# Gated cross-attention, one core: the context and gate products of two batches as seven block products instead of eight

### Which function is being tuned?

```
# x (32, 128, 512) f32, memory (32, 128, 256) f32, W_mem (512, 256), W_gate (512, 1024)
memory_proj = einsum('bme,de->bmd', memory, W_mem)
scores = einsum('bnd,bmd->bnm', x, memory_proj) / sqrt(512)
attn = softmax(scores, axis=-1)
memory_context = einsum('bnm,bmd->bnd', attn, memory_proj)
gate = sigmoid(einsum('bnf,df->bnd', concat([x, memory_context], -1), W_gate) + b_gate)
fused = x + gate * memory_context
out = fused * rsqrt(mean(fused ** 2, -1) + 1e-6) * norm_w
```

### What was edited?

Two batches 2j and 2j+1 of a group form a pair. Their a tiles (two halves of 128 columns of e each) against [wt | wa] are a 2x2 by 2x2 block product: eight block products before, each three matmuls, and seven after, by a Strassen scheme in Winograd's form. The combined weights (tc, four 128x512 tiles) are made once, at the start. For each pair VectorE makes four 128x128 sums of a blocks, ScalarE and VectorE split them, TensorE makes seven products (pair_p1 to pair_p7), and two partial results are copied from one bank to another by ScalarE (seed_beta, seed_delta), onto which TensorE then accumulates without a start flag. VectorE adds the fifth product and the bias (bias_on_p5), and then a partial sum (bias_on_u4); the gate of each batch is read with one of these two in place of the bias. The gate's x part of the odd batch is accumulated last, onto the same bank. The first two batches of group 0 and the four of the last group stay as they were, so 13 of 16 pairs take the new way. The order of the work on ScalarE, VectorE and TensorE in a group is new, softmax is signalled by pairs, and the queue of transfers sends the swapped attention ahead of a store.

```diff
...
+        s_hi, s_lo = sb("s_hi", [P, 2, 4, S], F32R), sb("s_lo", [P, 2, 4, S], F32R)
...
+        tc, tc_hi, tc_lo = wx_raw, wc_hi, wc_lo
...
+        ps_alpha, ps_beta, ps_gamma, ps_delta, ps_eps = ps_ctx[0], ps_gate[1], ps_gate[0], ps_ctx[1], ps[0]
...
+            def split_a_pair(g, j):
+                b, n = 2 * j, GB * g + 2 * j
+                act.wait_ge(a_made, n + 1)
+                hi(a_hi[:, b], a_of(b)).then_inc(a_hi_done, 1)
+                act.wait_ge(sum_done, 4 * (2 * g + j) - 3)
+                hi(a_hi[:, b + 1, 1], ps_a[b + 1][:, S:2 * S]).then_inc(a_hi_done, 1)
+
+            def split_sums(g, j):
+                act.wait_ge(sum_done, 4 * (2 * g + j))
+                hi(s_hi[:, j], s_sum[:, j]).then_inc(s_hi_done, 1)
+
+            def seed_beta(g, j):
+                act.wait_ge(p1_made, 2 * g + j)
+                act.wait_ge(z_done, GB * g + 2 * j)
+                act.copy(ps_beta[:, :], ps_alpha[:, :]).then_inc(seed1_done, 1)
+
+            def seed_delta(g, j):
+                act.wait_ge(u3_made, 2 * g + j)
+                act.wait_ge(u_done, GB * g + 2 * j)
+                act.copy(ps_delta[:, :], ps_beta[:, :]).then_inc(seed2_done, 1)
...
+            def slots(g, p, loads=None, split=True):
+                split_a_pair(g, 0)
+                split_sums(g, 0)
+                split_a_pair(g, 1)
+                square(g - 1, GB - 1)
+                keep_q(g + 1)
+                split_sums(g, 1)
+                seed_beta(g, 0)
+                softmax_pair(g + 1, 0)
+                seed_delta(g, 0)
+                softmax_pair(g + 1, 1)
+                tanh(g, 0)
+                if split:
+                    split_xt(g + 2, p, 0, loads)
+                square(g, 0)
+                seed_beta(g, 1)
+                tanh(g, 1)
+                if split:
+                    split_xt(g + 2, p, 1, loads)
+                seed_delta(g, 1)
+                square(g, 1)
+                tanh(g, 2)
+                if split:
+                    split_xt(g + 2, p, 2, loads)
+                square(g, 2)
+                if split:
+                    split_xt(g + 2, p, 3, loads)
+                tanh(g, 3)
...
+            def sum_pair(g, j):
+                b, n, done = 2 * j, GB * g + 2 * j, 4 * (2 * g + j) - 4
+                dve.wait_ge(a_made, n + 2)
+                dve.tensor_reduce(s_sum[:, j, 0], ps_a[b + 1][:, 0:2 * S].rearrange("p (k s) -> p s k", k=EC), AX.X,
+                                  ALU.add).then_inc(sum_done, 1)
+                dve.wait_ge(a_hi_done, n + 1)
+                dve.wait_ge(sum_done, done + 1)
+                dve.tensor_tensor(s_sum[:, j, 1], s_sum[:, j, 0], ps_a[b][:, 0:S], ALU.subtract).then_inc(sum_done, 1)
+                dve.wait_ge(sum_done, done + 2)
+                dve.tensor_tensor(s_sum[:, j, 3], ps_a[b][:, S:2 * S], s_sum[:, j, 1], ALU.subtract).then_inc(sum_done, 1)
+                lo(a_lo[:, b], a_of(b), a_hi[:, b]).then_inc(a_lo_done, 1)
+                dve.wait_ge(a_hi_done, n + 2)
+                dve.tensor_tensor(s_sum[:, j, 2], ps_a[b + 1][:, S:2 * S], s_sum[:, j, 1],
+                                  ALU.subtract).then_inc(sum_done, 1)
+                lo(a_lo[:, b + 1, 1], ps_a[b + 1][:, S:2 * S], a_hi[:, b + 1, 1]).then_inc(a_lo_done, 1)
+            def split_sums(g, j):
+                dve.wait_ge(s_hi_done, 2 * g + j)
+                lo(s_lo[:, j], s_sum[:, j], s_hi[:, j]).then_inc(s_lo_done, 1)
+            def bias_on_p5(g, j):
+                dve.wait_ge(z_done, GB * g + 2 * j)
+                dve.wait_ge(p5_made, 2 * g + j)
+                dve.tensor_tensor(e_bias[:, :], ps_eps[:, :], bias[:, :], ALU.add).then_inc(e_bias_done, 1)
+            def bias_on_u4(g, j):
+                dve.wait_ge(e_bias_done, 2 * g + j)
+                dve.wait_ge(u2_made, 2 * g + j)
+                dve.tensor_tensor(e_sum[:, :], ps_beta[:, :], e_bias[:, :], ALU.add).then_inc(e_sum_done, 1)
+            def add_pair(g, b):
+                dve.wait_ge(out_done, GB * g + b - 1)
+                dve.wait_ge(e_sum_done, 2 * g + b // 2)
+                dve.wait_ge(gate_made, GB * g + b + 1)
+                other = e_bias if b % 2 else e_sum
+                dve.tensor_tensor(row[:, b % 2], ps_gate[b % 2][:, :], other[:, :], ALU.add).then_inc(z_done, 1)
+            def combine_weights(n):
+                if n == 0:
+                    dve.wait_ge(ld_wt, 16)
+                    dve.wait_ge(wx_lo_done, DC)
+                    dve.tensor_tensor(tc[:, 0, :], ps_ctx[0][:, :], wt_raw[:, 0, :], ALU.subtract).then_inc(tc_done, 1)
+                elif n == 1:
+                    dve.wait_ge(tc_done, 1)
+                    dve.tensor_tensor(tc[:, 1, :], ps_ctx[1][:, :], tc[:, 0, :], ALU.subtract).then_inc(tc_done, 1)
+                elif n == 2:
+                    dve.wait_ge(tc_done, 2)
+                    dve.tensor_tensor(tc[:, 2, :], tc[:, 1, :], wt_raw[:, 0, :], ALU.subtract).then_inc(tc_done, 1)
+                else:
+                    dve.tensor_tensor(tc[:, 3, :], wt_raw[:, 1, :], tc[:, 1, :], ALU.subtract).then_inc(tc_done, 1)
+            def split_combined(h):
+                pair = slice(2 * h, 2 * h + 2)
+                dve.wait_ge(tc_hi_done, h + 1)
+                lo(tc_lo[:, pair, :], tc[:, pair, :], tc_hi[:, pair, :]).then_inc(tc_lo_done, 1)
...
+            def slots(g, p, loads, before, second=False, split=True):
+                split_xt(g + 1, 1 - p, GB - 1)
+                sum_pair(g, 0)
+                weigh(g - 1, GB - 1)
+                split_sums(g, 0)
+                fuse(g - 1, GB - 1, 1 - p, before)
+                sum_pair(g, 1)
+                split_sums(g, 1)
+                finish(g - 1, GB - 2, stores=not second)
+                keep_q(g + 1)
+                finish(g - 1, GB - 1, stores=not second)
+                bias_on_p5(g, 0)
+                softmax_bias(g + 1, 0)
+                bias_on_u4(g, 0)
+                softmax_bias(g + 1, 1)
+                add_pair(g, 0)
+                normalise(g + 1)
+                weigh(g, 0)
+                fuse(g, 0, p, loads)
+                transpose_blocks(g + 1)
+                add_pair(g, 1)
+                bias_on_p5(g, 1)
+                if split:
+                    split_xt(g + 2, p, 0)
+                bias_on_u4(g, 1)
+                weigh(g, 1)
+                fuse(g, 1, p, loads)
+                finish(g, 0)
+                if split:
+                    split_xt(g + 2, p, 1)
+                add_pair(g, 2)
+                finish(g, 1)
+                weigh(g, 2)
+                fuse(g, 2, p, loads)
+                if split:
+                    split_xt(g + 2, p, 2)
+                add_pair(g, 3)
...
+            def onto(dst, left, right):
+                pe.matmul(dst, left[0], right[0], start=False, stop=False, skip_group_check=True)
+                pe.matmul(dst, left[0], right[1], start=False, stop=False, skip_group_check=True)
+                return pe.matmul(dst, left[1], right[0], start=False, stop=True, skip_group_check=True)
...
-                    pe.wait_ge(a_lo_done, GB * g - 2)
+                    pe.wait_ge(a_lo_done, GB * g - 3)
                 for k in range(EC):
-                    if first and k:
-                        pe.wait_ge(a_lo_done, 2)
+                    if k:
+                        pe.wait_ge(a_lo_done, GB * g - 2)
...
+                    pe.wait_ge(e_bias_done, 2 * g - 1)
...
+            def add_gate_x(g, p, b):
+                for c in range(DC):
+                    last = onto(ps_beta[:, :], (xt_hi[:, p, c, b], xt_lo[:, p, c, b]),
+                                   (wx_hi[:, c], wx_lo[:, c]))
+                last.then_inc(gate_made, 1)
+            def pair_p1(g, j):
+                pe.wait_ge(a_lo_done, GB * g + 2 * j + 1)
+                pe.wait_ge(u_done, GB * g + 2 * j - 1)
+                product(ps_alpha[:, :], (a_hi[:, 2 * j, 0], a_lo[:, 2 * j, 0]), (wt_hi[:, 0], wt_lo[:, 0]),
+                        True, True).then_inc(p1_made, 1)
+            def pair_p5(g, j, first=False):
+                pe.wait_ge(s_lo_done, 2 * g + j)
+                pe.wait_ge(q0_done, g + 2)
+                if not first:
+                    pe.wait_ge(e_bias_done, 2 * g + j - 1)
+                product(ps_eps[:, :], (s_hi[:, j, 0], s_lo[:, j, 0]), (tc_hi[:, 0], tc_lo[:, 0]),
+                        True, True).then_inc(p5_made, 1)
+            def pair_p6(g, j):
+                pe.wait_ge(seed1_done, 2 * g + j)
+                onto(ps_beta[:, :], (s_hi[:, j, 1], s_lo[:, j, 1]), (tc_hi[:, 1], tc_lo[:, 1])).then_inc(u2_made, 1)
+            def pair_p2(g, j):
+                onto(ps_alpha[:, :], (a_hi[:, 2 * j, 1], a_lo[:, 2 * j, 1]), (wt_hi[:, 1], wt_lo[:, 1])).then_inc(ctx_made, 1)
+            def pair_p7(g, j):
+                pe.wait_ge(e_sum_done, 2 * g + j)
```

(224 more changed lines are left out.)

### What did one profiled run look like?

The page is one execution under the profiler, slowest core; times in us unless marked ns, Lnnn a source line. Parts: engine busy times, 40 slices in busy tenths (PEclk is TensorE's granted clock), DMA queues, the critical chain, the costliest instruction groups (busy, mean ns, idle before and its releaser), DMA issues.

```text
span 263.9 us, 3707 instructions
## 1 busy us (share of the span) xinstructions
PE 257.5 (98%) x1276; PEld 216.6 (82%) x1276; DVE 155.1 (59%) x278; ACT 97.4 (37%) x251; POOL 29.2 (11%) x71
## 2 busy tenths in 40 slices
PE   8999999999999999999999999999999999999991
PEld 4888888888888888888888888888888888888891
DVE  3787387727657285654856267581856537454464
ACT  4685244604324043431535043240434314242222
POOL 1000011111111011110111110110111101111211
PEclk9999999999999999999999999999999999999998
DMA  7999903583243814157231832435141532112112
GB/s 237 405 393 374 404 17 106 160 304 151 101 140 106 343 68 131 71 179 302 79 119 49 305 163 106 132 107 210 40 148 52 170 151 79 40 42 79 40 42 81
DMA packets 15998, 41.08 MB, mean 156 GB/s; under 512 B 1776, under 2 KB 5616, under 8 KB 14064
## 3 DMA queue, kind: packets, MB, share of 16 engines
q1 hardware_dynamic: 15840, 40.77, 42.2%
q10 hardware_dynamic: 144, 0.13, 0.1%
HBM read 30.67 MB, written 10.22 MB: 155 GB/s over the span
## 4 chain that ended last, share of the span: by engine, by line
PE 95%; issue 2%; DVE 1%; ACT 1%; POOL 0%; POOLq 0%; DVEq 0%
PE ps_gate L662 16%; PE ps_gate L664 16%; PE ps_gate L663 16%; PE ps_ctx L662 6%; PE ps_ctx L664 6%; PE ps_ctx L663 6%; PE ps L743 5%; PE ps L722 5%; PE ps L662 5%; PE ps L664 5%; PE ps L663 5%; PE ps_gate L816 1%; PE ps L694 1%; PE ps L697 1%; PE ps L700 1%
## 5 line engine op out<-in xcount | busy, mean ns | idle before, releaser
L322 ACT ACTIVATE row<-row 128x512 f32<-128x512 f32 x31 | 19.6, 632 | 88.7 <-DVE row L501 88.5
L662 PE MATMUL ps_gate<-wx_hi,xt_hi 128*128 128x512 f32 (+1 forms) x128 | 50.8, 397 | 0.0
L664 PE MATMUL ps_gate<-wx_hi,xt_lo 128*128 128x512 f32 (+1 forms) x128 | 49.5, 387 | 0.0
L663 PE MATMUL ps_gate<-wx_lo,xt_hi 128*128 128x512 f32 (+1 forms) x128 | 49.4, 386 | 0.0
L501 DVE TENSOR_TENSOR row<-ps_gate,bias 128x512 f32<-128x512 f32 x31 | 21.4, 690 | 32.2 <-PE ps_gate L664 32.0
L508 DVE SCALAR_TENSOR_TENSOR row<-row,ps_ctx 128x512 f32<-128x512 f32 x31 | 21.3, 688 | 21.6 <-ACT row L322 21.6
L265 POOL TENSOR_TENSOR safe_sq<-mean_sq,eps 128x1 f32<-128x1 f32 x31 | 8.2, 264 | 224.0 <-ACT squares L316 224.0
L316 ACT ACTIVATE squares<-row 128x512 bf16<-128x512 f32 x31 | 19.6, 631 | 30.8 <-DVE row L515 30.8
L664 PEld LDWEIGHTS ps_gate<-wx_hi,xt_lo 128*128 128x128 f32 x128 | 24.0, 188 | 5.1
L663 PEld LDWEIGHTS ps_gate<-wx_lo,xt_hi 128*128 128x128 f32 x128 | 24.1, 188 | 4.5
L662 PEld LDWEIGHTS ps_gate<-wx_hi,xt_hi 128*128 128x128 f32 x128 | 24.1, 188 | 4.4
(11 more groups left out here) (102 smaller groups left out, 393.9 us busy)
## 6 DMA issues: line engine op xcount, KB each, us to landing
x_rows<-x_dram SPq DMA_DIRECT2D x8, 1024.0 KB, 5.3
out_dram<-result SPq DMA_DIRECT2D x31, 256.0 KB, 2.0
xt_raw<-x_t_dram SPq DMA_DIRECT2D x7, 1024.0 KB, 7.8
mt<-mem_t_dram SPq DMA_DIRECT2D x8, 512.0 KB, 3.6
m<-mem_dram SPq DMA_DIRECT2D x8, 512.0 KB, 3.4
blocks_dram<-spare SPq DMA_DIRECT2D x7, 256.0 KB, 2.0
spare<-blocks_dram SPq DMA_DIRECT2D x28, 64.0 KB, 2.0
x_rows<-head_dram SPq DMA_DIRECT2D x4, 384.0 KB, 4.9
```

The costliest lines, as they stand in the source:

```text
L322: act.activation(row[:, b % 2], row[:, b % 2], ACT.Tanh, scale=0.5).then_inc(tanh_done, 1)
L662: pe.matmul(dst, left[0], right[0], start=first, stop=False)
L663: pe.matmul(dst, left[0], right[1], start=False, stop=False)
L664: return pe.matmul(dst, left[1], right[0], start=False, stop=end)
```

### What were the times without the change?

| | before |
|---|---|
| time, median of three runs (range) | 265.89 us (265.69 to 266.24) |
| the profiled execution's own time | 265.71 us |
| its span in the trace | 263.9 us |
| PE busy | 257.5 us (98%), 1276 instructions |
| PE weight loads busy | 216.6 us (82%) |
| VectorE busy | 155.1 us (59%), 278 instructions |
| ScalarE busy | 97.4 us (37%), 251 instructions |
| GpSimd busy | 29.2 us (11%) |
| chain of waits that ended last | PE 95%, issue 2%, DVE 1%, ACT 1% |
| DMA | 41.08 MB, mean 156 GB/s |

### What did the forecast say?

The prediction took TensorE to bound the kernel wherever the change acts, busy for 30.00 of 30 us in the middle. Its sum was 265.9 - 8.8 (removed products) + 0.6 (small stalls) = 257.7 us, range 256.6 to 261.2 us.

### What happened to the run time?

The kernel now needs 3.0% less time.

The changed kernel takes 258.15 us (median; 257.44 to 258.56), the kernel before beside it 265.94 us: a ratio of 0.9704, with a 95% interval of 0.968 to 0.9728. That is 7.8 us less.

What follows compares the result with a forecast made beforehand.

Steps and rivals of the forecast that it cites:

- One block product less in 13 pairs: On TensorE, one product of three matmuls removed per pair, no matmul added: 13 x 0.68 = 8.8 us, all on the path.
- VectorE gets about 3 us a pair: VectorE's added sums, split and additions, less a quarter of old splits: about 6 us a group, with 12 of 30 free.
- ScalarE was forecast some 2 us a pair: ScalarE's added work in each pair: some 2 us, with 19 of 30 us free.
- Margins of 0.2 to 0.6 us at the tightest hand-overs inside a pair: TensorE's waits for ScalarE's copy and VectorE's addition: 1.3 us or more of other work against about 0.9 us with signals.
- the place that was named first: The sums and split freeing the bank for the queries, first of the tightest places, counted with margins of 0.2 to 0.6 us.
- 0.6 us for small stalls: Allowance added to the forecast time for small stalls, most of them in the first group: 0.6 us.
- The other way: VectorE, in order and a third busier, late at three hand-overs a pair: 15.6 us lost, 272.7 us; chance of slower 0.06.

### Why was the prediction right: the matmul count paid in full, and the extras cost 0.9 us?

The forecast was 257.7 us, in a range of 256.6 to 261.2 us; measured were 258.15 us, from 265.94 us.

The main cause is the number of matmuls on an engine that hardly ever waits. The kernel before has TensorE busy for 30.00 of 30 us in the middle, at full clock, with matmuls of 512 columns that start 0.227 us apart, and the change takes 39 of its 1276 instructions away, 13 pairs of batches with three matmuls less, each 0.227 us. Two runs show this from either side. With the fifth product made twice, so that the changed kernel had eight products again, the time went back to 266.63 us, 0.3% above the 265.70 us of the kernel before beside it, and a group of batches took 30.85 us against 30.83. With one of eight products simply left out of the kernel before, it fell to 257.08 us, 29.47 us a group. The new order of the work gains nothing of its own.

Point by point:

- *One block product less in 13 pairs, 13 x 0.68 = 8.8 us, all on the path.* Right. Leaving out the products plainly gave 8.6 us (265.70 to 257.08); putting one back in each pair of the changed kernel took 8.5 us (8.7 us by the ratios to the kernel before). By the Trainium skill's "TensorE: Matmul & The Clock Gate", section "Back-to-back issue gap", the isolated gap of a warm matmul of N columns is N / 2.4 + 2.5 ns, 216 ns for 512. The trace has 227 ns, 5% more; by this formula of the Trainium skill the sum, an estimate, would be 39 x 0.216 = 8.4 us. That section of the Trainium skill has about 131 ns for 512 columns as the sustained spacing in a stream of weight loads and matmuls; this trace, 227 ns with a weight load for every matmul, does not show it, and the measurement decides.
- *VectorE gets about 3 us a pair, 6 us a group, and has room for it.* Right in size. The list that the forecast gives for it, a reduction and three small sums at 0.42 us each, a split and two additions at 0.69 us, less 0.2 us, adds up to 3.5 us a pair and not 3; it measured less than that since a small sum of 128 columns takes 0.29 us. VectorE is busy for 23.5 us of a 29.5 us group, against 18.0 us in the kernel before with one of eight products left out: 5.5 us more. ScalarE was forecast some 2 us a pair and got less: 13.68 against about 10.5 us a group, 1.6 us a pair. An extra VectorE operation of 0.6 us in each of six groups, placed where VectorE idles for 2.2 us, left the time where it was (258.29 us), so its total was not what counted.
- *Margins of 0.2 to 0.6 us at the tightest hand-overs inside a pair, where TensorE waits for a bank (the memory it writes its results to) that ScalarE or VectorE has to finish with.* Right for the copies and the additions: in the second pair of group 3 the copy by ScalarE ends at 129.63 and the product onto it starts at 130.08, the addition by VectorE ends at 131.72 and the product behind it starts at 132.12, and both matmuls start 0.23 us behind the one ahead of them, so nothing is lost. Wrong at the place that was named first, the sums and the split that free the bank for the queries: the margin there is nothing. The operation ends 0.17 us ahead of the matmul, and these 0.17 us are the time of the hand-over itself: with one more operation of 0.60 us ahead of the sums in six groups the kernel took 261.89 us, 3.7 us more, every added 0.60 us passed on. Had they been slack, it would have been 2.6 us. (Where TensorE had to wait for this split, the record of its first matmul begins 0.05 to 0.15 us behind the split's end and the next one follows late; counted back from that next one, work went on 0.16 us behind the end in one case, 113.19 to 113.35, and 0.23 us in another, 52.65 to 52.88.) That this hand-over was met in four of six groups is in part luck: with VectorE's list 0.6 us longer ahead of it, the time would have been the 261.9 us of that run, beyond the range of the forecast. The Trainium skill's "Perfetto Trace Analysis", section "Optimizing Scalar/DVE Operations", speaks of ScalarE and VectorE causing bubbles on other engines though they aren't saturated; that run agrees, with VectorE at about 80% of a group.
- *0.6 us for small stalls, most of them in the first group.* The term is a little too small: the traces have 0.9 us. Against the kernel before with one of eight products left out, the six full groups took 0.63 us more in group 1 and 0.28 us in the other five together, 0.15 us of them in group 6 at the same hand-over. By the ratios to the kernel before the two differ by 0.9 us too, and with eight products again the changed kernel took 0.9 us more than the kernel before. With about 8.7 us gained and 0.9 us lost, 265.94 us becomes 258.1 us. In group 1 VectorE comes out of the short group 0 late: it adds to the last gate at 49.80 us, 0.69 us after the products a began by the timeline (0.30 us in group 3), and TensorE waits for the bank. That the start of group 0 is the cause of this lateness is read from the timeline; no run took it away.
- *The other way, VectorE late by 0.4 us at three hand-overs of each pair, 272.7 us.* Did not come. By the starts of the matmuls TensorE was held at one hand-over of a group only, the one that frees the bank for the queries, by 0.6 us in group 1 and 0.15 us in group 6.

### What carries over to other kernels?

When TensorE is busy for the whole of a stretch, a matmul less is worth about its distance to the next (8.6 us measured of 8.8 us counted here), so a scheme that trades matmuls for additions pays in full if every extra step is done before TensorE comes to it. Count that hand-over by hand-over and not by busy shares: the same 0.6 us of VectorE work cost 3.7 us in front of the one wait with nothing to spare, and nothing at a place where VectorE idled. And take the delay of the signal, here some 0.16 to 0.23 us, off a gap before you call it slack.

### What did the runs show of the hardware that was not expected?

VectorE's short operations on a bank are cheap. Splits of a that read it start 0.34 us (256 columns) and 0.20 us (128 columns) ahead of the next operation, though their records are 0.41 and 0.28 us long:

```profile
111.33 0.41 DVE L488 TENSOR_TENSOR a_lo<-ps,a_hi 128x256 fp32r<-128x256 f32 x1
111.67 0.28 DVE L564 TENSOR_TENSOR s_sum<-ps,s_sum 128x128 f32<-128x128 f32 x1
111.86 0.28 DVE L488 TENSOR_TENSOR a_lo<-ps,a_hi 128x128 fp32r<-128x128 f32 x1
112.06 0.68 DVE L617 SCALAR_TENSOR_TENSOR row<-row,ps_ctx 128x512 f32<-128x512 f32 x1
```

From these two sizes, an estimate: about 1.1 ns a column and 0.06 us besides. The Trainium skill's "Perfetto Trace Analysis", section "Optimizing Scalar/DVE Operations", gives a per-instruction overhead of about 60 ns for VectorE on SBUF and about 125 ns on PSUM; these operations read PSUM (the banks) and SBUF, and fit the first figure. For TensorE, the wait that was written as 0.35 us of idle time cost 0.6 us by the starts.
